# A graph layer and a routed expert network: one release per visit, row sums on ScalarE, 448 tiles sorted by matmul

## The edit

It has five parts.

- **Release.** A visit now has one increment. At the end of a visit that frees its batch, behind the sort tiles, TensorE adds 4 to `slot_done`. `node_onehot_used` is gone; VectorE and ScalarE wait for freed slots too, and where a visit frees none, `bucket_done` stands in its place. One VectorE instruction less computes the reciprocal of a bucket's counts.
- **Sums on ScalarE.** The sums of a row and of its squares come from ScalarE's accumulator during `positions(0)`, for which x is loaded right behind the edges, and is loaded again later. VectorE has one inverse root over all 51 columns (`row_scales`). ScalarE makes the normalised rows and the high part, and ten subtractions of VectorE (`low_rows`) are set between the rounds of `positions(1)`.
- **Masks.** GpSimd makes a 128x50 mask, and ScalarE widens it to `spread_row`. `iota_half` is made by VectorE.
- **Loops written out.** The count and place phases of VectorE are straight code. The bias rows are folded before the weights, and TensorE's second count phase waits for the copy of the bias alone.
- **448 tiles** of d=0 are sorted by matmul, and 336 go through the list.

```diff
-SORTED_TILES = 400
+SORTED_TILES = 448
+COUNT_LOW = (4, 6, 8, 10, 12)
+PLACE_LOW = (1, 3, 5, 7, 9)
+LN_GROUPS = NB // LB
+SLOT_CREDIT = 7 * BATCH
...
 # GpSimd
-            g.memset(spread_row, 0.0).then_inc(S["spread_ready"], 1)
+            g.memset(spread_base[:], 0.0).then_inc(S["spread_ready"], 1)
             pool.wait_ge(S["spread_ready"], 1)
...
-            g.affine_select(out=spread_row, in_=spread_row, compare_op=ALU.not_equal, fill=1.0,
-                            base=-HALF, pattern=[[-1, NB], [0, P]], channel_multiplier=1
-                            ).then_inc(S["spread_ready"], 1)
-            g.iota(iota_half, [[1, STEPS]], base=0, channel_multiplier=0,
-                   allow_small_or_imprecise_dtypes=True).then_inc(S["half_ready"], 1)
-            pool.wait_ge(S["half_ready"], 1)
-            g.tensor_scalar(iota_half, iota_half, -0.5, None, ALU.add).then_inc(S["half_ready"], 1)
+            g.affine_select(out=spread_base[:], in_=spread_base[:], compare_op=ALU.not_equal, fill=1.0,
+                            base=-HALF, pattern=[[-1, NB]], channel_multiplier=1).then_inc(S["spread_ready"], 1)
...
-                        pool.wait_ge(S["slot_done"], d * NS + i + BATCH - ring_slots[d])
+                        pool.wait_ge(S["slot_done"], SLOT_CREDIT + d * NS + i + BATCH - ring_slots[d])
 # SyncE
             sp.dma_start(key, edges).then_inc(S["edges_in"], 16)
+            for k in range(2):
+                sp.dma_start(ln_x[k], x_b[k]).then_inc(ln_in[k], 16)
...
+            for s_ in range(2, LN_GROUPS):
+                sp.wait_ge(S["ln_stats"], s_ - 1)
+                sp.dma_start(ln_x[s_ % 2], x_b[s_]).then_inc(ln_in[s_ % 2], 16)
             for k in range(2):
+                sp.wait_ge(S["ln_stats"], LN_GROUPS - 1 + k)
                 sp.dma_start(ln_x[k], x_b[k]).then_inc(ln_in[k], 16)
...
+            for s_ in range(LN_GROUPS):
+                if s_ + 2 < LN_GROUPS:
+                    sp.wait_ge(S["h_ready"], s_ + 1)
+                    sp.dma_start(ln_x[s_ % 2], x_b[s_ + 2]).then_inc(ln_in[s_ % 2], 16)
+                sp.wait_ge(S["split_ready"], s_ + 1)
+                sp.dma_start(table_b[s_], ln_split[s_ % 2]).then_inc(store_landed[s_ % 2], 16)
+                sp.wait_ge(store_landed[s_ % 2], (s_ // 2 + 1) * 16)
+                sp.sem_inc(S["table_stored"], 1)
 # ScalarE
-            act.sem_inc(S["split_ready"], 2)
-            with act.Fori(0, NB // LB // 2) as r:
-                for k in range(2):
-                    act.wait_ge(S["table_stored"], r * 2 + (k + 1))
...
+            act.wait_ge(S["spread_ready"], 3)
+            a.copy(spread_row, spread_base[:].rearrange("p (b o) -> p b o", o=1).to_broadcast([P, NB, P])
+                   ).then_inc(S["spread_ready"], 1)
+
+            def ln_sums(s_):
+                k = s_ % 2
+                act.wait_ge(ln_in[k], (s_ // 2 + 1) * 16)
+                for t_ in range(LB):
+                    col = s_ * LB + t_
+                    ins = a.activation(ln_h[k][:, t_, :], ln_x[k][:, t_, :], ACT.Identity, scale=-1.0 / D,
+                                       accum_out=neg_mean[:, col:col + 1])
+                ins.then_inc(S["ln_mean"], 1)
+                act.wait_ge(S["ln_mean"], s_ + 1)
+                for t_ in range(LB):
+                    col = s_ * LB + t_
+                    ins = a.activation(ln_h[k][:, t_, :], ln_x[k][:, t_, :], ACT.Square, bias=neg_mean[:, col:col + 1],
+                                       accum_out=square_sum[:, col:col + 1])
+                ins.then_inc(S["ln_stats"], 1)
+
+            def ln_rows(s_):
+                k = s_ % 2
+                act.wait_ge(ln_in[k], (LN_GROUPS // 2 + s_ // 2 + 1) * 16)
+                if s_ >= 2:
+                    act.wait_ge(S["table_stored"], s_ - 1)
+                for t_ in range(LB):
+                    col = s_ * LB + t_
+                    ins = a.activation(ln_h[k][:, t_, :], ln_x[k][:, t_, :], ACT.Identity,
+                                       scale=rstd_big[:, col:col + 1], bias=mean_big[:, col:col + 1])
+                ins.then_inc(S["h_ready"], 1)
+                act.wait_ge(S["h_ready"], s_ + 1)
+                a.copy(ln_split[k][:, :, 0:D], ln_h[k]).then_inc(S["hi_ready"], 1)
+
+            for s_ in range(LN_GROUPS):
+                ln_sums(s_)
             act.wait_ge(S["fold_summed"], 1)
+            a.copy(gate_bias[0:2, 0:2 * D], banks[0][0:2, 0:2 * D])
+            a.copy(gate_bias[0:2, 2 * D:G3], banks[1][0:2, 0:D]).then_inc(S["bias_folded"], 1)
+            act.wait_ge(S["fold_summed"], 2)
...
+            act.wait_ge(S["rows_scaled"], 1)
+            for s_ in range(LN_GROUPS):
+                ln_rows(s_)
...
-                act.wait_ge(S["node_onehot_used"], at_ + (OH + 1 - SETS))
+                act.wait_ge(S["slot_done"], b * BATCH + (SLOT_CREDIT - (SETS - 2) * BATCH))
 # VectorE
-            def layer_norm():
...
+            def row_scales():
+                v.wait_ge(S["ln_stats"], LN_GROUPS)
+                inverse_root(step, rstd[:], square_sum[:], root_a[:], root_b[:], D)
+                e.tensor_scalar(rstd_plus[:], rstd[:], 1.0, None, ALU.add)
+                e.tensor_scalar(rstd_big[:], rstd[:], LO_SCALE, None, ALU.mult)
+                step(e.tensor_tensor(mean_scaled[:], neg_mean[:], rstd[:], ALU.mult))
+                e.tensor_scalar(mean_big[:], mean_scaled[:], LO_SCALE, None, ALU.mult).then_inc(S["rows_scaled"], 1)
+
+            def low_rows(s_):
+                k = s_ % 2
+                v.wait_ge(S["hi_ready"], s_ + 1)
+                e.tensor_tensor(ln_split[k][:, :, D:2 * D], ln_h[k], ln_split[k][:, :, 0:D], ALU.subtract
+                                ).then_inc(S["split_ready"], 1)
...
                 if d == 0:
                     v.wait_ge(S["consts"], N_CONSTS)
+                    e.tensor_scalar(iota_half, iota_cols[:], -0.5, None, ALU.add).then_inc(S["half_ready"], 1)
...
-                with v.Fori(0, COUNT_GROUPS // 2) as r:
...
+                for g_ in range(COUNT_GROUPS):
+                    v.wait_ge(S["onehot_used"], u0 + g_ + 1)
+                    for b in range(g_ * GROUP, min(g_ * GROUP + GROUP, NB)):
+                        onehot(slice(b, b + 1), b % (2 * GROUP), iota_down)
+                    if d == 1 and g_ in COUNT_LOW:
+                        low_rows(COUNT_LOW.index(g_))
...
-                with v.Fori(0, NB // 8 - 1) as r:
...
+                for h_ in range(PLACE_GROUPS):
...
+                    if d == 1 and h_ in PLACE_LOW:
+                        low_rows(len(COUNT_LOW) + PLACE_LOW.index(h_))
...
             positions(0)
-            layer_norm()
+            row_scales()
             positions(1)
...
-                    v.wait_ge(S["node_onehot_used"], at_ + (OH + 1 - SETS))
+                    v.wait_ge(S["slot_done"], b * BATCH + (SLOT_CREDIT - (SETS - 2) * BATCH))
...
-                    v.wait_ge(S["node_onehot_used"], at_ + (d * VISITS + 1))
+                    v.wait_ge(S["slot_done"], b * BATCH + (d * NS + SLOT_CREDIT - (OH - 2) * BATCH))
...
-                e.tensor_scalar(inv_count[:, 0:1], counts[k][:, 0:1], 1.0, None, ALU.max
+                e.tensor_scalar(inv_count[:, 0:1], counts[k][:, 0:1], 1.0, LO_SCALE, ALU.max, ALU.mult
                                 ).then_inc(S["inv_step"], 1)
...
-                e.tensor_scalar(inv_count[:, 2:3], inv_count[:, 1:2], 1.0 / LO_SCALE, None, ALU.mult
-                                ).then_inc(S["inv_step"], 1)
 # TensorE: fold_weights() multiplies the bias rows first, into banks 0 and 1, and the weights into 2 to 7
-                    pe.wait_ge(S["fold_done"], 1)
+                    pe.wait_ge(S["bias_folded"], 1)
...
+                if d == 1:
+                    pe.wait_ge(S["fold_done"], 1)
...
-                        summed = t.matmul(sums[k][:, :], oh, rows, start=False, stop=False, skip_group_check=True)
+                        t.matmul(sums[k][:, :], oh, rows, start=False, stop=False, skip_group_check=True)
                         ins = t.matmul(counts[k][:, 0:1], oh, ones_col[:], start=False, stop=False,
                                        skip_group_check=True)
-                        if q == BATCH - 1 and frees:
-                            summed.then_inc(S["slot_done"], BATCH)
                     if d == 0:
                         for i in range(VISIT_TILES):
                             ins = sort_tile(at_ * VISIT_TILES + (past + i), i, at_)
-                    ins.then_inc(S["node_onehot_used"], 1)
+                    if frees:
+                        ins.then_inc(S["slot_done"], BATCH)
...
-            pe.wait_ge(S["node_onehot_used"], OH + VISITS)
+            pe.wait_ge(S["bucket_done"], NB)
             pe.sem_inc(S["sort_summed"], 1)
```

189 lines of the change are left out of this document (53 added, 136 removed).

## The program it belongs to

```
h   = layernorm(x)
in  = mean over edges into a row of (h[src] @ W_in.T + b_in)
out = mean over edges out of a row of (h[dst] @ W_out.T + b_out)
gi, gh = [in, out] @ W_ih.T + b_ih,  h @ W_hh.T + b_hh
r, z = sigmoid(gi_r + gh_r), sigmoid(gi_z + gh_z)
n   = tanh(gi_n + r * gh_n)
x   = x + (1 - z) * h + z * n
x   = x + sum over the two best experts of weight * mlp3_e(layernorm(x))
```

## Where the time went without the edit

| | us |
|---|---|
| median of 3 runs | 3228.31 |
| the profiled execution | 3225.96 |
| its span | 3224.2 |
| GpSimd busy | 2275.8 (71%) |
| TensorE busy | 2485.8 (77%) |
| VectorE busy | 2135.0 (66%) |
| ScalarE busy | 836.3 (26%) |
| first list write, last list write | 141.38, 658.20 |
| gather of d=0, first and last issue | 671.29, 1696 |
| gather of d=1, first and last issue | 1722.15, 2731 |

### One profiled run, no edit

The page is one execution under the profiler, slowest core; times in us unless marked ns, Lnnn a source line. Parts: engine busy times, 40 slices in busy tenths (PEclk is TensorE's granted clock), DMA queues, the critical chain, the costliest instruction groups (busy, mean ns, idle before and its releaser), DMA issues. The chain is left out here.

```text
span 3224.2 us, 68778 instructions
## 1 busy us (share of the span) xinstructions
PE 2485.8 (77%) x14180; PEld 1527.8 (47%) x14181; DVE 2135.0 (66%) x7172; ACT 836.3 (26%) x1328; POOL 2275.8 (71%) x2224
## 2 busy tenths in 40 slices
PE   4506699948888888788885888888888888488885
PEld 2202355524444444444442555555555555377774
DVE  8878999757777777777773666666666766622221
ACT  0030366512222222222220111111111111144443
POOL 3177777767777777777775777777777776167785
PEclk9957999979999999999997999999989999699998
DMA  2040000043333333333332444444444444135454
GB/s 77 17 122 9 1 1 0 0 142 107 109 109 109 107 107 107 102 103 107 106 107 83 128 127 128 127 127 129 128 127 124 134 125 119 34 66 79 78 80 53
DMA packets 167884, 293.80 MB, mean 91 GB/s; under 512 B 46611, under 2 KB 112916, under 8 KB 167830
## 3 DMA queue, kind: packets, MB, share of 16 engines
q0 software_dynamic: 109056, 235.68, 28.6%
q10 hardware_dynamic: 38566, 36.42, 3.4%
q1 hardware_dynamic: 20208, 21.15, 2.1%
HBM read 250.60 MB, written 42.49 MB: 91 GB/s over the span
## 5 line engine op out<-in xcount | busy, mean ns | idle before, releaser
L423 POOL DMA_INDIRECT ring<-split_rows,live x784 | 787.5, 1004 | 250.7 <-issue 234.6
L423 POOL DMA_INDIRECT over<-split_rows,gather_row x784 | 771.8, 984 | 238.7 <-issue 234.1
L1564 PE MATMUL bank<-over,over 128*128 (+1 forms) x4728 | 862.2, 334 | 10.4 <-DVE over L961 5.3
L1564 PEld LDWEIGHTS bank<-over,over 128*128 (+1 forms) x4728 | 455.9, 98 | 351.7 <-issue 122.9
L390 POOL DMA_INDIRECT list<-sort,sort x384 | 392.9, 1023 | 238.8 <-issue 124.9
L1638 PE MATMUL bank<-over,dense 128*128 x980 | 291.6, 399 | 150.3 <-SPq L518 75.9
L957 DVE TENSOR_SCALAR over<-iota_cols,live,live 128x128 f16 x1564 | 394.9, 317 | 1.0 <-issue 0.7
L1638 PE MATMUL bank<-ring,dense 128*128 x980 | 284.8, 392 | 115.2 <-issue 66.9
L1639 PE MATMUL bank<-ones_col,dense 128*128 128x1 f16 x1960 | 330.6, 169 | 0.0
L578 ACT ACTIVATE over<-live,live 128x788 f16 x245 | 222.2, 946 | 322.3 <-PE bank L1564 186.4
L1638 PEld LDWEIGHTS bank<-over,dense 128*128 x980 | 98.4, 100 | 313.6 <-issue 231.3
(11 more groups left out here) (296 smaller groups left out, 3674.6 us busy)
## 6 DMA issues: line engine op xcount, KB each, us to landing
ring<-split_rows,live POOLq DMA_INDIRECT x784
over<-split_rows,gather_row POOLq DMA_INDIRECT x784, 2.8
dense<-in_x ACTq DMA_DIRECT2D x52, 128.0 KB
...
norm<-in_x SPq DMA_DIRECT2D x10, 640.0 KB, 5.6
split_rows<-norm SPq DMA_DIRECT2D x10, 640.0 KB, 4.0
...
```

The costliest lines, as they stand in the source:

```text
L423: g.indirect_dma_start(out=rings[d][:, i % ring_slots[d], :], out_offset=None, in_=table[:], in_offset=bass.IndirectOffsetOnAxis(ap=gather ...
L1564: ins = t.matmul(bank[h][:, 0:HS + 1], rows_(half), slots(h), start=False, stop=False, skip_group_check=True)
```

## Expected

GpSimd bounds the kernel: its back-to-back gather DMAs, and before them its list writes. The decode moves from 663.55 to 574.8, by -88.8 us, with everything behind it, so the median goes from 3228.3 to 3139.5, say 3140; range 3130 to 3148.

## Timing with the edit

The kernel now needs 2.3% less time.

The changed kernel takes 3155.6 us, the median of 4 runs (3153.2 to 3159.8), against 3228.6 before. The ratio is 0.9774, with a 95% interval of 0.9751 to 0.9796. The profiled execution took 3153.2 us (span 3151.3). It is 72.7 us shorter than that of before, where the forecast was 88.8.

The account below looks back on a forecast made before the run.

Parts of the forecast that it names:

- Which path bounds the head: Before the first gather: GpSimd's list writes end last, letting the decode start at 574.8 us; VectorE and TensorE end at 570.5.
- The start: From VectorE's first instruction to the first one-hot: 16.5 us less on both paths, as the wide masks go.
- The place rounds: VectorE's place phases: straight code takes 3.01 us a round against 3.17 in the loop, 3.1 us saved in each direction.
- The list writes: GpSimd's path in the head: 336 writes at 1.335 us each, 448.6 us, from 121.8 to 570.4.
- rivals 2 and 3: List writes in the head: slow at 1.42 us each, 3168 us (0.06); quick at 1.27, 3135 us (0.06).
- VectorE's path: VectorE and TensorE in the head: the end of the sort by matmul moves from 636.0 to 570.5 us.
- Rival 1: Head: VectorE's path ends last, some 20 us late at 590.5, giving 3155 us; chance 0.14.
- The ring: Gather slots in the first gather: later release leaves 0.6 us to spare; GpSimd's waits for `slot_done` stay under 10 us.
- Rivals 4 and 5: First gather: slots released too late, 3145 to 3189 us (0.05), or enough to be slower than before, 3240 us (0.03).
- The gathers at 0: Both gathers: one increment less, the shorter lead and one VectorE instruction less per bucket change the time by 0.
- the lock of the port: GpSimd can't write descriptors while a fast-mode VectorE instruction holds their shared port; weighed against list writes at 1.335 us.
- the outer one: Wider range for the whole time, 3128 to 3168 us, leaving out the slower case, most of rival 4 and rival 1's end.

## Afterwards

### Why the prediction was right, and where it was not

**Which path bounds the head: right.** GpSimd's list ends last, and from its last write to the decode and to the gather it takes what it took.

**The start: 16.5 us forecast, 17.8 measured.** The first one-hot stands at 13.28, and stood at 31.09. The first instruction takes 0.62 us. x behind the edges held nothing back: the wait for the edges is 5.75 us and was 6.06.

**The place rounds: too small a term.** I took the straight code behind the loop, 3.01 us. Where all is straight code a round takes 48.90 - 46.10 = 2.80: with the start, the first list write moved by 26.0 us to 115.42, where I had 121.8. That is 6.4 us more. The 25 rounds, from the first mask to the last, took 105.60 - 40.66 = 64.9 us, and 130.67 - 57.84 = 72.8 before: 7.9 less where I had 3.1.

**The list writes: right with 1.335.** (567.71 - 115.42) / 336 = 1.346 us. The rates of rivals 2 and 3, 1.42 and 1.27, would put the last write's end at 592.5 and 542.1.

**VectorE's path: all hidden, and 17 us shorter than forecast** (553.35 against 570.5). `row_scales` took 119.08 - 115.65 = 3.4 us for 4.0. The second direction, from its first instruction to the sort's first one-hot, took 249.37 - 119.08 = 130.3 us and 363.69 - 242.80 = 120.9 before: 9.4 more, where the terms gave 18.8. The ten subtractions are 14.1 of it (each starts the next instruction 1.41 us later) and the waits for ScalarE 8.3 for 5.5; the place rounds gave 8.7 for 3.1, the code around them some 1.5, and 3 us of waits for TensorE went away, where I had added 1.5. The sort's matmuls took 303.1 us (250.3 to 553.35) for 448 tiles, 0.676 us each, so 48 are 32.5 for 32.3. The waits of VectorE in the second direction (for whom: us, times, longest):

```profile
DVE over L842 <- ACT over L571: 8.3, 4, 3.4
```

Rival 1 is out: the sums end at 66.9 us, with nearly 50 us of slack. Timeline, ACT, one sum of each kind and the next work behind the sums:

```profile
21.21 0.40 ACT L550 ACTIVATE over<-norm 128x256 f32<-128x256 f32 x1
21.52 0.18 ACT L550 ACTIVATION_READ_ACCUMULATOR over<-norm 128x1 f32 x1
...
23.44 0.49 ACT L556 ACTIVATE over<-norm,neg_mean 128x256 f32<-128x256 f32 x1
23.84 0.19 ACT L556 ACTIVATION_READ_ACCUMULATOR over<-norm,neg_mean 128x1 f32 x1
...
117.26 0.58 ACT L576 COPY gate_bias<-bank 2x512 f32<-2x512 f32 x1 [50.40 <-PE bank L1470]
```

**The ring: right.** GpSimd waited for no slot in the first gather, where up to 10 us were allowed. The least time between a release and the DMA that needs the slots was 1.3 us in the trace; the prediction had 0.6 for its visit, which has 2.8. Rivals 4 and 5 didn't happen.

**The gathers at 0: wrong, and this is the step that failed.** "In the second gather no sort tiles stand behind the rows, and nothing changes" and "VectorE and ScalarE may now prepare two visits ahead of TensorE and not three [...]: 0". 11.0 and 11.4 us were lost there in the DMA instructions; with 4 us won back between and behind the gathers, that is the 19 us that the head's gain lost on the way. In the second gather the runs put it down to the new wait of VectorE, which spreads its node one-hots from 0.78 to 0.86 us. In the first, the old release gave back 5 of the 14 ns; there more DMAs start inside the wide sort one-hots (155 for 58), and the cause of that stays open. I asked of each edit only whether somebody would wait for it. The time of GpSimd's DMA instruction itself I took for fixed, though the page gave two means for it, 1004 and 984 ns, and its shortest ones are 0.94 to 0.95: some 75 us above that were there to be seen before the change. I had the lock of the port in hand, weighed it for the list writes alone, and did not ask whether the new wait changes how VectorE's two-input one-hots lie beside the gathers.

**"If the first gather starts near 582 and the time isn't near 3140, the ring is wrong": wrong.** It started at 579.8, the time is 3155.6, and the ring is sound. The forecast of 3140 was 16 us low; with the 23 us of the gathers, less 3 us in the head and 4 behind, the sum comes out at 3156.

**That 3155.6 lies in the range is luck.** The forecast's own range, 3130 to 3148, doesn't hold it; the outer one, 3128 to 3168, does, and it was made that wide for a path in the head that ends late. Rival 1 even names 3155, but with a first gather that starts some 16 us later. It started 2.7 us earlier than forecast, and the loss came behind it. The direction, and the gain in the head, were right by their mechanism.
